# A decayed linear-attention kernel: decay levels and diagonal in 64x64 array tiles instead of 64x128

## The edit

The diagonal and the levels up to 32 are now formed per half chunk of 64 tokens, in 64x64 tiles of the array: twice as many matmuls, each with 64 weight columns in place of 128 and half of the moving columns. Their results are compact (64 columns per head and chunk), so VectorE's masked copies go into a new tile `near` of half the columns; level 32 moves from ScalarE to VectorE (six masked copies per group instead of five). ScalarE lays the two halves of `near` into `A` (two copies of 64x512) and still copies level 64, whose matmuls now load 64 weight columns. `A` is zeroed once at the start; ScalarE cuts the masks and a unit matrix to shape once. Each batch of matmuls is preceded by a no-operation on TensorE.

```diff
-HALF = Q // 2
+BW = 64
+NB = Q // BW
+NEAR = sum(2 * _l <= BW for _l in LEVELS)
+PARTS = 1 + len(LEVELS) - NEAR
+HALF = BW // 2
...
-NEAR = 5
...
+            nc.gpsimd.memset(A[:], 0.0)
...
+            def near_blocks(g):
+
+                act.wait_ge(A_near, NEAR * g + NEAR)
+                wait_last(act, o_psum, 2 * g)
+                for b in range(NB):
+                    lo, hi = b * BW, (b + 1) * BW
+                    last = nc.scalar.copy(A[lo:hi, :, lo:hi], near[lo:hi])
+                last.then_inc(A_parts, 1)
+
...
-                far(g, 5)
                 if not first and not last:
                     silus(g, 5, 6)
+                near_blocks(g)
                 far(g, 6)
...
+            for b in range(NB):
+                lo, hi = b * BW, (b + 1) * BW
+                nc.scalar.copy(unit[lo:hi], ident[lo:hi, lo:hi])
+                last = nc.scalar.copy(near_masks[lo:hi], of_levels[lo:hi, 0:NEAR, b * HALF:(b + 1) * HALF])
+            last.then_inc(block_masks, 1)
...
-                n = 2 * J * CH
-                nc.vector.tensor_tensor(A[:].rearrange("p e a t -> p (e a) t"), pair(DIAG_PAIR),
-                                        ident.rearrange("p (a t) -> p a t", a=1).to_broadcast([P, n, Q]),
+                wait_last(dve, A_parts, PARTS * g)
+                nc.vector.tensor_tensor(near[:], pair(DIAG_PAIR)[:, :, 0:BW],
+                                        unit[:].rearrange("p (a t) -> p a t", a=1).to_broadcast([P, 2 * J * CH, BW]),
                                         ALU.mult).then_inc(diag_written, 1)
...
                 nc.vector.copy_predicated(
-                    A[:].rearrange("p e a (b h l) -> p (e a) b h l", h=2, l=Ln)[:, :, :, 1],
-                    masks[:, m0:m0 + HALF].bitcast(U32).rearrange("p (a b l) -> p a b l", a=1, l=Ln).to_broadcast(
+                    near[:].rearrange("p a (b h l) -> p a b h l", h=2, l=Ln)[:, :, :, 1],
+                    near_masks[:, n].bitcast(U32).rearrange("p (a b l) -> p a b l", a=1, l=Ln).to_broadcast(
                         [P, m, nbq, Ln]),
...
+                pe.nop(nofuse=True)
                 for a in range(J * CH):
                     j, c = divmod(a, CH)
                     for e in range(2):
                         lo, hi = e * HS, (e + 1) * HS
-                        last = nc.tensor.matmul(bank[DIAG_PAIR + e][:, a * Q:(a + 1) * Q], k[lo:hi, c, j * Q:(j + 1) * Q],
-                                                ru[lo:hi, c, j * Q:(j + 1) * Q], start=True, stop=True)
+                        for b in range(NB):
+                            at, t = b * BW, j * Q + b * BW
+                            last = nc.tensor.matmul(bank[DIAG_PAIR + e][at:at + BW, a * Q:a * Q + BW], k[lo:hi, c, t:t + BW],
+                                                    ru[lo:hi, c, t:t + BW], start=True, stop=True)
                 last.then_inc(diag_psum, 1)
...
+                pe.nop(nofuse=True)
+                span, rows = (BW, BW) if n < NEAR else (2 * Ln, Ln)
                 for a in range(J * CH):
                     j, c = divmod(a, CH)
                     for e in range(2):
                         lo, hi = e * HS, (e + 1) * HS
-                        late = q[lo:hi, c, j * Q:(j + 1) * Q].rearrange("p (b h l) -> p b h l", h=2, l=Ln)[:, :, 1]
-                        last = nc.tensor.matmul(
-                            bank[LEVEL_PAIR[n % 2] + e][:, a * Q:a * Q + HALF].rearrange("p (b l) -> p b l", l=Ln),
-                            k[lo:hi, c, j * Q:(j + 1) * Q], late, start=True, stop=True)
+                        for at in range(0, Q, span):
+                            t = j * Q + at
+                            late = q[lo:hi, c, t:t + span].rearrange("p (b h l) -> p b h l", h=2, l=Ln)[:, :, 1]
+                            last = nc.tensor.matmul(
+                                bank[LEVEL_PAIR[n % 2] + e][at:at + rows, a * Q:a * Q + span // 2].rearrange(
+                                    "p (b l) -> p b l", l=Ln),
+                                k[lo:hi, c, t:t + rows], late, start=True, stop=True)
                 last.then_inc(level_psum, 1)
...
-                pe.wait_ge(A_far, 2 * g + 1)
+                pe.wait_ge(A_near, NEAR * g + NEAR)
...
-                    pe.wait_ge(A_far, 2 * g + 2)
-                    pe.wait_ge(A_near, NEAR * g + NEAR)
+                    pe.wait_ge(A_parts, PARTS * g + PARTS)
```

More of the change, by code:

```diff
@@ L62 @@
 _at = 0
-for _name, _n in [("had", P), ("had_neg", P), ("ident", P), ("heads", 2), ("masks", HALF * len(LEVELS))]:
+for _name, _n in [("had", P), ("had_neg", P), ("ident", P), ("heads", 2), ("masks", Q // 2 * len(LEVELS))]:
     CONST[_name] = (_at, _at + _n)
@@ L131, in build @@
         had, had_neg, ident, heads, masks = (const[:, CONST[n][0]:CONST[n][1]] for n in CONST)
+        unit = sb("unit", [P, BW])
+        near_masks = sb("near_masks", [P, NEAR, HALF])
         neghalf = sb("neghalf", [P, J * HEADS])
@@ L149, in build @@
         gT = sb("gT", [P, CH, TG])
-        A = sb("A", [P, 2, J * CH, Q])
+        near = sb("near", [P, 2 * J * CH, BW])
+        A = sb("A", [P, 2 * J * CH, Q])
         kT = sb("kT", [P, J, CH, P])
@@ L189, in build @@
         zeroed = sem("zeroed")
+        block_masks = sem("block_masks")
         tanh_loaded = sem("tanh_loaded")
@@ L219, in build @@
         A_near = sem("A_near")
-        A_far = sem("A_far")
+        A_parts = sem("A_parts")
         kT_psum = sem("kT_psum")
@@ L496, in far @@
                 act.wait_ge(level_psum, 7 * g + n + 1)
-                act.wait_ge(A_near, NEAR * g + NEAR)
-                from_ = pair(LEVEL_PAIR[n % 2])
-                to = A[:].rearrange("p e a t -> p (e a) t")
+                wait_last(act, o_psum, 2 * g)
                 for b in range(Q // (2 * Ln)):
                     lo = 2 * Ln * b
-                    last = nc.scalar.copy(to[lo:lo + Ln, :, lo + Ln:lo + 2 * Ln], from_[lo:lo + Ln, :, Ln * b:Ln * (b + 1)])
-                last.then_inc(A_far, 1)
+                    last = nc.scalar.copy(A[lo:lo + Ln, :, lo + Ln:lo + 2 * Ln], pair(LEVEL_PAIR[n % 2])[lo:lo + Ln, :, 0:Ln])
+                last.then_inc(A_parts, 1)
             def head_variance(g):
@@ L625, in _ @@
             v_out(0)
+            act.wait_ge(L["const"], 16)
+            of_levels = masks.rearrange("p (n t) -> p n t", t=Q // 2)
+            for b in range(NB):
[3 more added lines that the diff above has]
+            last.then_inc(block_masks, 1)
             g_out(0)
@@ L672, in diagonal @@
                 dve.wait_ge(diag_psum, g + 1)
-                wait_last(dve, o_psum, 2 * g)
-                n = 2 * J * CH
-                nc.vector.tensor_tensor(A[:].rearrange("p e a t -> p (e a) t"), pair(DIAG_PAIR),
-                                        ident.rearrange("p (a t) -> p a t", a=1).to_broadcast([P, n, Q]),
+                wait_last(dve, A_parts, PARTS * g)
+                nc.vector.tensor_tensor(near[:], pair(DIAG_PAIR)[:, :, 0:BW],
+                                        unit[:].rearrange("p (a t) -> p a t", a=1).to_broadcast([P, 2 * J * CH, BW]),
                                         ALU.mult).then_inc(diag_written, 1)
@@ L702, in level @@
                     return
-                m0 = HALF * n
-                nbq = Q // (2 * Ln)
+                nbq = BW // (2 * Ln)
                 m = 2 * J * CH
                 nc.vector.copy_predicated(
-                    A[:].rearrange("p e a (b h l) -> p (e a) b h l", h=2, l=Ln)[:, :, :, 1],
-                    masks[:, m0:m0 + HALF].bitcast(U32).rearrange("p (a b l) -> p a b l", a=1, l=Ln).to_broadcast(
+                    near[:].rearrange("p a (b h l) -> p a b h l", h=2, l=Ln)[:, :, :, 1],
+                    near_masks[:, n].bitcast(U32).rearrange("p (a b l) -> p a b l", a=1, l=Ln).to_broadcast(
                         [P, m, nbq, Ln]),
@@ L923, in _ @@
             token_mix(1)
-            dve.wait_ge(L["const"], 16)
+            dve.wait_ge(block_masks, 1)
             turn(0, first=True)
@@ L1054, in level @@
                     else:
-                        pe.wait_ge(A_near, NEAR * g + n - 1)
+                        pe.wait_ge(A_near, NEAR * g + min(n - 1, NEAR))
+                pe.nop(nofuse=True)
+                span, rows = (BW, BW) if n < NEAR else (2 * Ln, Ln)
                 for a in range(J * CH):
@@ L1086, in chunk @@
                     for e in range(2):
-                        last = nc.tensor.matmul(bank[OUT_BANK][:, at + e * HS:at + (e + 1) * HS], A[:, e, j * CH + c],
+                        last = nc.tensor.matmul(bank[OUT_BANK][:, at + e * HS:at + (e + 1) * HS], A[:, e * J * CH + j * CH + c],
                                                 vs[:, j, c * P + e * HS:c * P + (e + 1) * HS], start=False, stop=e == 1)
```

## The computation

```python
def step(S, inputs):
    r_t, k_t, v_t, w_t = inputs
    kv = k_t[..., :, None] * v_t[..., None, :]
    out_t = jnp.einsum('bhn,bhnm->bhm', r_t, u[None, :, :, None] * kv + S)
    S = kv + w_t[..., :, None] * S
    return (S, out_t)
...
_, outs = jax.lax.scan(step, S0, (rh, kh, vh, wh))
```

## Where the time went without the edit

| what | value |
|---|---|
| median of 3 runs | 247.48 us (247.14 to 248.69) |
| the profiled execution's own time | 250.26 us |
| its span in the profile | 248.4 us |
| mean granted TensorE clock | 0.947 of full speed |
| TensorE busy (matmul; weight load) | 232.6 us (94%); 191.5 us (77%) |
| VectorE, ScalarE, GpSimd busy | 149.3 us (60%), 86.2 us (35%), 75.9 us (31%) |
| TensorE, levels (line 1061), 448 instructions | busy 34.6 us |
| VectorE, masked copies into `A` (line 706), 20 | busy 18.7 us, 936 ns each |
| VectorE, diagonal into `A` (line 675), 4 | busy 4.9 us, 1217 ns each |
| ScalarE, block copies into `A` (line 502), 12 | busy 5.2 us, 433 ns each |

### One profiled run, no edit

One profiled execution on the slowest core, in us unless ns is written; L12 is line 12 of the kernel. 1 busy time (PEld: TensorE's weight loads), 2 busy tenths in 40 slices (PEclk: granted clock), 3 DMA queues, 4 the chain that ended last, 5 costly groups with the idle time before them and its releaser, 6 DMA issues.

```text
span 248.4 us, 4531 instructions
## 1 busy us (share of the span) xinstructions
PE 232.6 (94%) x1644; PEld 191.5 (77%) x1644; DVE 149.3 (60%) x332; ACT 86.2 (35%) x225; POOL 75.9 (31%) x82
## 2 busy tenths in 40 slices
PE   7899999999979999999979999999899889999992
PEld 5568568487749899977758999877679889868992
DVE  2279898934445885534947963548659743355433
ACT  2127500135651235231562235214542245103520
POOL 1170044735830123233610233055201323111541
PEclk9999975699995899997999999999999999999997
DMA  6806600000020000000030000000110000000101
GB/s 192 334 0 246 243 0 4 0 0 0 4 85 0 0 3 4 1 0 0 3 127 0 0 0 0 0 0 0 44 41 3 1 3 1 3 0 0 42 3 42
DMA packets 4928, 8.86 MB, mean 36 GB/s; under 512 B 592, under 2 KB 3248, under 8 KB 4528
## 3 DMA queue, kind: packets, MB, share of 16 engines
q1 hardware_dynamic: 4496, 8.39, 9.4%
q10 hardware_dynamic: 416, 0.25, 0.4%
HBM read 7.60 MB, written 1.05 MB: 35 GB/s over the span
## 4 chain that ended last, share of the span: by engine, by line
issue 40%; PE 37%; POOL 10%; DVE 9%; ACT 2%; POOLq 1%; DVEq 0%; ACTq 0%
PE bank L1163 9%; PE bank L1061 6%; POOL h_lo L388 5%; PE bank L1014 4%; PE bank L986 2%; PE bank L1174 2%; PE bank L949 2%; DVE wdec L698 2%; PE bank L1130 1%; PE bank L1114 1%; POOL grs L366 1%; DVE qk L691 1%; PE bank L959 1%; PE bank L1040 1%; POOL x_g L359 1%
## 5 line engine op out<-in xcount | busy, mean ns | idle before, releaser
L388 POOL TENSOR_TENSOR h_lo<-h,h_hi 128x256 fp32r<-128x256 f32 x32 | 23.4, 735 | 75.4 <-ACT h_hi L560 75.4
L1061 PEld LDWEIGHTS bank<-qk 64*128 64x128 f32 x448 | 31.1, 210 | 9.1 <-DVE qk L691 3.6
L1061 PE MATMUL bank<-qk 64*128 64x64 f32 x448 | 34.6, 299 | 2.3 <-DVE qk L691 1.5
L691 DVE TENSOR_TENSOR qk<-qk,wdec 128x512 f32<-128x512 f32 x28 | 25.3, 905 | 12.4 <-PE bank L1061 11.8
L545 ACT ACTIVATE sg<-bank,wsu 128x256 f32<-128x256 f32 x32 | 15.2, 474 | 48.1 <-PE bank L1163 48.1
L657 DVE SCALAR_TENSOR_TENSOR mixed<-bank,vec,xx 128x256 f32<-128x256 f32 x40 | 17.2, 476 | 15.9 <-PE bank L986 15.5
L829 DVE SCALAR_TENSOR_TENSOR h<-bank,wsu,sg 128x256 f32<-128x256 f32 x32 | 15.3, 478 | 14.9 <-ACT sg L545 14.9
L1163 PE MATMUL bank<-xh_hi,wu_lo 128*128 128x256 f32 x64 | 20.7, 324 | 0.2 <-DVE xh_lo L822 0.2
L1174 PE MATMUL bank<-wd_hi,h_lo 128*128 128x256 f32 x64 | 19.8, 309 | 0.0
L706 DVE COPY_PREDICATED A<-const,bank 128x512 f32<-128x512 uint32 x20 | 18.7, 936 | 0.0
L1174 PE MATMUL bank<-wd_hi,h_hi 128*128 128x256 f32 x64 | 18.5, 289 | 0.0
(11 more groups left out here) (135 smaller groups left out, 506.3 us busy)
## 6 DMA issues: line engine op xcount, KB each, us to landing
wdownT<-wdown_dram SPq DMA_DIRECT2D x1, 1024.0 KB, 6.8
wup<-wup_dram SPq DMA_DIRECT2D x1, 1024.0 KB, 6.6
wgate<-wgate_dram SPq DMA_DIRECT2D x1, 1024.0 KB, 9.6
xtok<-xtok_dram SPq DMA_DIRECT2D x4, 256.0 KB, 3.2
xT<-xT_dram SPq DMA_DIRECT2D x3, 257.0 KB, 3.6
out_dram<-outs SPq DMA_DIRECT2D x3, 256.0 KB, 2.2
const<-const_dram SPq DMA_DIRECT2D x1, 417.0 KB, 7.4
xT<-xT_dram SPq DMA_DIRECT2D x1, 256.0 KB, 3.4
```

The costliest lines, as they stand in the source:

```text
L388: nc.gpsimd.tensor_tensor(hs[1][:, it], h[:, it % HB], hs[0][:, it].bitcast(F32), ALU.subtract).then_inc(hl_ready, 1)
L691: nc.vector.tensor_tensor(late_q_early_k, late_q_early_k, w, ALU.mult).then_inc(qk_scaled, 1)
L1061: last = nc.tensor.matmul(bank[LEVEL_PAIR[n % 2] + e][:, a * Q:a * Q + HALF].rearrange("p (b l) -> p b l", l=Ln), k[lo:hi, c, j * Q:(j + 1 ...
```

## On the chip

New time over old: 0.962, so faster.

The changed kernel takes 239.38 us (median of 4 runs); its ratio to the kernel before (248.08 us, median of 4 runs) is 0.962, 95% interval 0.953 to 0.972. One of the four runs, 297.38 us at a mean granted clock of 0.65, is left out of the ratio; the others are 238.57, 239.21 and 239.55 us. The profiled execution of after is the one of 238.57 us, span 236.7 us; that of before had a span of 248.4 us.

What follows compares the result with a forecast made beforehand. The prediction took TensorE to bound the levels in groups 1 to 3, with VectorE still holding levels back in group 0. Its terms, +5 - 1.7 + 1.4 - 1 = about +4 us, gave 252 us, range 239 to 268.

Steps and rivals of the forecast that it cites:

- its rival: Levels and diagonals: both column halves load and run at once, level about 0.7 us, 9 us back, about 239 us; faster 0.29.
- the mechanism it relied on: TensorE's levels: weight columns, not moving columns, set the pace; some 54 ns per instruction scale with the clock, 11 ns fixed.
- The step that failed: 24 levels and 4 diagonals on TensorE: 32 x (27 + 11) ns = 1.22 us each, 0.18 us more, +5 us in all.
- The smaller error in the price: TensorE's levels before: sixteen matmuls in 1.04 us read as 65 ns each, of which 11 ns fixed per instruction.
- Level 64: The four levels 64 on TensorE: 16 x 38 ns each, giving 1.7 us back.
- ScalarE's copies ahead of the transpose of `k`: After the levels: two 64x512 copies delay the copy of `k`'s transpose, 0.7 us in each of groups 1 and 2, +1.4 us.
- VectorE's halved copies: Half of each 0.71 us masked copy and of the diagonal saved: about 1 us in group 0, slack in groups 1 to 3.

## Afterwards

### Why the prediction was wrong

Forecast were 252 us and a loss; measured were 239.4 us and a gain of 3.8% (2.8 to 4.7%). That is the lower end of the forecast's range, the place of its rival and not of the mechanism it relied on. A record is one instruction of the profile; a batch is the matmuls of one level or of the diagonal, 16 records before and 32 after (level 64 still 16).

**The cause.** TensorE's batches of the diagonal and the levels became short, 0.60 us instead of 1.04 at the full clock, since the two column halves of the array work at once. In the trace of after four records, of two row halves and two column halves, start within 0.02 us, and the next four 0.06 us later; before, two start together, and the next two 0.11 us later. Three runs show it too. With the old batches alone put back the kernel took 247.6 us, as before the change (ratio 1.000, 0.997 to 1.004): the batches are all of the net gain. With half of the matmuls left out, so that 16 records stood in one column half, a batch still took 0.58 us and the kernel 238.2 us: the second half runs beside the first. With the same matmuls ordered one column half after the other a batch took 0.85 us and the kernel 242.1 us. The Trainium skill's page "TensorEngine Tiling (Array Packing)", section "Tiling Modes", says that different tiles can load weights and multiply in parallel; these runs agree.

**The step that failed.** The prediction priced an instruction with 64 weight columns at 38 ns and multiplied it by the 32 of a batch, one behind the other: 1.22 us, 0.18 us more than before. The price was too high, but that is the smaller part: measured were 29 ns, from runs that left out matmuls until a batch had 16 and 8 records, all in one column half (0.58 and 0.35 us). One behind the other, 32 of them would still have made 32 x 29 ns + 0.13 us = 1.06 us, no gain at all. What failed is the overlap, which it put at nothing: two column halves each take a record every 29 ns at the same time, so 16 prices count and not 32, 16 x 29 ns + 0.13 us = 0.6 us. The rows before showed that the moving columns did not set the pace (the diagonal has twice as many at 1.09 us against 1.04); they did not show that the array has two column halves that can be filled at the same time. The prediction named this as its strongest way to the other side (batches of 0.7 us, 9 us back, 239 us) and gave being faster a chance of 0.29. That 239 us is the measured time is partly luck: a batch gave back 0.44 us and not 0.34, and not all of it reached the kernel's time.

**The smaller error in the price.** The prediction split 1.04 us evenly over 16 records, 65 ns each. A batch of 8 such records, from a run that left out the other half, took 0.59 us: 56 ns a record and about 0.13 us for the batch, however many records it has (what that part consists of is not shown). It put a fixed part on each instruction that belongs to the batch. The page "TensorE: Matmul & The Clock Gate" of the Trainium skill, section "LDWEIGHTS (loading the stationary operand)", gives a weight load columns / 1.2 ns, 53 ns for 64 and 107 ns for 128. An estimate by it, with the two row halves at once as the pairs of records in the traces show, is 27 and 53 ns a record, near the 29 and 56 ns measured.

**Level 64.** It was priced at 16 x 38 ns = 0.61 us and took 0.62 us (from 86.99 us to the next matmuls at 87.61 us in group 1), since its 16 records stand in one column half: right, and the even split did no harm here because the batch still has 16 records (16 x 29 ns + 0.13 us = 0.59 us by the measured prices).

**ScalarE's copies ahead of the transpose of `k`.** A loss of 0.7 us in each of groups 1 and 2 was forecast. It came: from the transposes of `k` to the second chunk's output of group 1 it is 6.42 us after (91.01 to 97.43 us) and 5.59 us before (98.83 to 104.42 us), 0.83 us more, of which 0.5 us is the longer wait for the transpose of `k` (0.78 against 0.28 us). With the old batches put back the same stretch was 6.29 us, 0.7 us more, so there it is the copies' and not the batches'. The forecast had nothing in group 3. There the stretch went from 4.15 to 4.94 us, but stayed at 4.14 us with the old batches: in that group the copies cost time only beside short batches.

**VectorE's halved copies.** About 1 us was forecast, in group 0, with VectorE in its slack elsewhere. With the old batches put back the kernel gained nothing from them on balance (247.6 us), and VectorE waited the longer for TensorE, 15.9 us instead of 11.8. With the new ones VectorE lost its slack: with its copies done twice the kernel took 241.5 us, some 2 us more, and TensorE then waited 3.3 us for VectorE instead of 0.9 us. Part of VectorE's room came from a term the forecast did not have: in the rows read from group 2 its scaling fell from 1.08 to 0.69 us, while GpSimd's operation beside it rose from 0.74 to 1.07 us; with the old batches put back the scaling was 1.07 us again. The slack was read from the kernel before, at a period of 2.66 us a level; the change shortens that period to 2.2 us.

**What of the gain did not arrive.** Eight batches shorter by 0.44 to 0.47 us make some 14 us over four groups; the levels became 12 to 15 us shorter in the profiled executions, the kernel 9 us. Behind the levels of groups 1 to 3 about 0.8 us each went to ScalarE's copies, and in the profiled execution another 1.6 us to a low granted clock after group 2 (0.95 from 140 to 172 us; 1.00, and 1.6 us less, in the run with the halves one after the other). The same stretch was as long (32.7 us, 0.95) in the run with 8 records of 128 columns a batch, and with one column half only the low clock stood after groups 0 and 1 instead, so it is not peculiar to the changed kernel. What calls it up stays open.

### What to carry to other kernels

When a batch of small matmuls is limited by its weights, find the price of one record from two batch sizes (a slope and a fixed part), and ask how many tiles of the array can pay it at the same time before multiplying. Cutting full-width weights into two column halves with twice the instructions cost next to nothing for the second half here when the halves alternated (0.60 us for 32 records, 0.58 us for 16), and 0.25 us a batch when they did not; order the loops so that neighbours lie in different tiles. When the limiting engine gets faster, price its neighbours again at the new period: work that was free in the old one (here VectorE's copies) can be what limits the new.

### What the runs showed of the hardware

- Records in the two column halves need not start in program order: where the diagonal ended on one half and the next level began on the other, pairs of the level started at 124.71, 124.79 and 124.85 us between pairs of the earlier diagonal at 124.76, 124.82 and 124.88 us. This is the run with one half after the other; the profile models the ends of matmuls, so only starts are compared.
- The moving columns did not count at these sizes: the diagonal with 64 of them and the levels with 32 take the same batch time (0.62 and 0.60 us), as 128 and 64 did before (1.09 and 1.04 us).
- Where VectorE's scaling overlapped GpSimd's `h_lo` in the rows read, the one that started second was the long one: the scaling took 1.08 us and `h_lo` 0.74 before, 0.69 and 1.07 us after.
- At the low granted clock (0.50) a batch of 32 took 1.01 us against 0.60, and one of 16 wide records 1.90 against 1.04 us: neither doubled fully in these rows. An estimate with twice the measured 29 and 56 ns a record leaves 0.08 and 0.11 us, about the fixed part of a batch at the full clock, as if that part did not follow TensorE's clock.
